# Step 4 of a mixture-of-experts stage: rows gathered whole and turned on TensorE, and two short products before layer one

**Trace summary.** One profiled execution on the slowest core, in us unless ns is written; L12 is line 12 of the kernel. 1 busy time (PEld: TensorE's weight loads), 2 busy tenths in 40 slices (PEclk: granted clock), 3 DMA queues, 4 the chain that ended last, 5 costly groups with the idle time before them and its releaser, 6 DMA issues.

```text
span 1325.1 us, 21916 instructions
## 1 busy us (share of the span) xinstructions
PE 1290.7 (97%) x7245; PEld 1119.9 (85%) x7245; DVE 880.6 (66%) x1584; ACT 728.5 (55%) x1166; POOL 549.0 (41%) x606
## 2 busy tenths in 40 slices
PE   6999999999999999999998999999999999999995
PEld 5888888888888888878987998998989889898994
DVE  6555455554555544567675787888878788787873
ACT  7888832323223232234653665767567676675771
POOL 3333322221122211234425753846648275473741
PEclk9999999999999999999998999999999999999998
DMA  9999854554455544367716858376753786662331
GB/s 360 404 380 387 308 198 121 142 103 122 128 127 135 130 102 128 103 179 200 211 17 201 261 136 247 74 198 182 225 148 64 222 267 184 206 177 48 63 58 24
DMA packets 143157, 230.97 MB, mean 174 GB/s; under 512 B 36160, under 2 KB 74816, under 8 KB 143088
## 3 DMA queue, kind: packets, MB, share of 16 engines
q1 hardware_dynamic: 119136, 175.50, 42.7%
q0 software_dynamic: 23952, 54.59, 16.9%
HBM read 257.79 MB, written 30.96 MB: 218 GB/s over the span
## 4 chain that ended last, share of the span: by engine, by line
PE 91%; DVE 4%; DMA 1%; issue 1%; ACT 1%; POOL 1%; SPq 0%; POOLq 0%; DVEq 0%; ACTq 0%
PE bank L1502 30%; PE bank L1504 29%; PE bank L1503 29%; PE bank L1539 1%; PE bank L1560 1%; PE bank L1511 1%; PE bank L1623 1%; DMA row_in<-adj_in 1%; DMA x_g<-xln,row_x 1%; PE bank L1651 1%; DVE w_lo L1269 0%; POOL x_g L726 0%; DMA x_in<-x_in 0%; DVE h_lo L1313 0%; ACT bank L996 0%
## 5 line engine op out<-in xcount | busy, mean ns | idle before, releaser
L1502 PE MATMUL bank<-zs,a_hi 128*128 128x512 f32 x676 | 268.6, 397 | 0.7 <-DVE a_lo L1105 0.7
L1504 PE MATMUL bank<-zs,a_lo 128*128 128x512 f32 x676 | 264.8, 392 | 0.0
L1503 PE MATMUL bank<-zs,a_hi 128*128 128x512 f32 x676 | 263.9, 390 | 0.0
L1502 PE MATMUL bank<-xe_hi,w_hi 128*128 128x256 f32 x832 | 234.1, 281 | 0.9 <-DVE xe_lo L1282 0.6
L1503 PE MATMUL bank<-xe_lo,w_hi 128*128 128x256 f32 x832 | 233.6, 281 | 0.0
L1504 PE MATMUL bank<-xe_hi,w_lo 128*128 128x256 f32 x832 | 233.6, 281 | 0.0
L726 POOL DMA_INDIRECT x_g<-xln,row_x x156 | 201.0, 1288 | 60.4 <-issue 37.2
L1105 DVE TENSOR_TENSOR a_lo<-a_raw,a_hi 128x512 fp32r<-128x512 f32 (+1 forms) x182 | 117.0, 648 | 123.8 <-ACT a_hi L944 122.9
L944 ACT ACTIVATE a_hi<-a_raw 128x512 fp32r<-128x512 f32 (+1 forms) x182 | 108.4, 597 | 152.3 <-PE bank L1504 137.7
L1502 PE MATMUL bank<-w_hi,h_hi 128*128 128x512 f32 x472 | 186.6, 395 | 4.9 <-DVE h_lo L1313 4.8
L979 ACT ACTIVATE w_hi<-w_raw 128x1024 fp32r<-128x1024 f32 x124 | 129.5, 1063 | 109.0 <-PE bank L1504 106.3
(11 more groups left out here) (222 smaller groups left out, 2221.1 us busy)
## 6 DMA issues: line engine op xcount, KB each, us to landing
w_raw<-we_in SPq DMA_DIRECT2D x248, 512.0 KB
row_in<-adj_in SPq DMA_DIRECT2D x52, 832.0 KB, 6.8
a_raw<-adj_t_in SPq DMA_DIRECT2D x156, 256.0 KB, 3.2
x_in<-x_in SPq DMA_DIRECT2D x52, 256.0 KB, 4.5
be_sb<-be_in POOLq DMA_DIRECT2D x31, 256.0 KB, 5.7
out_rows<-x_in POOLq DMA_DIRECT2D x26, 256.0 KB, 4.2
xln<-x_n POOLq DMA_DIRECT2D x26, 256.0 KB, 4.7
a_raw<-adj_t_in SPq DMA_DIRECT2D x26, 128.0 KB, 3.9
```

The costliest lines, as they stand in the source:

```text
L1502: pe.matmul(dst, a_h, b_h, start=start, stop=False)
L1503: pe.matmul(dst, a_h, b_l, start=False, stop=False)
L1504: return pe.matmul(dst, a_l, b_h, start=False, stop=stop)
```

**Old kernel.**

| what | us |
|---|---|
| median of 3 runs | 1326.53 |
| lowest and highest | 1325.59 and 1328.65 |
| the profiled execution | 1326.7 |
| its span, first to last instruction | 1325.1 |
| PE busy (share of the span) | 1290.7 (97%) |
| DVE busy | 880.6 (66%) |
| ACT busy | 728.5 (55%) |
| POOL busy | 549.0 (41%) |

**Reference program.**

```
gate = softmax(relu(n @ gw1 + gb1) @ gw2 + gb2);  top 2 of 8, softmax over the two
out  = sum over experts e of combine[:, e] * (gelu(n @ we1[e] + be1[e]) @ we2[e] + be2[e])
```

**Patch.** Two edits. Step 4, the first step of the table, moves from the quarter-row way to the whole-row way, on all engines that ask `by_pe`. And in PE's `step`, two products of 8 columns (bf16, `upper` as weights, a slice of `ones_bf` as the moving operand) are written to bank 0 in front of layer one of every large step; nothing reads their result.

```diff
 def by_pe(at):
-    return at < EARLY or SMALL[at - 1]
+    return at <= EARLY or SMALL[at - 1]
...
                 if st.small:
                     hidden_small(st)
                 else:
+                    for _ in range(2):
+                        pe.matmul(bank[0][:, 0:E], upper[:, :], ones_bf[:, 0:E], start=True, stop=True)
                     for k in range(HC):
                         hidden(st, k)
                 if nxt is not None and by_pe(nxt.at):
```

**Effect.** The edit saved 0.81% of the run time.

The changed kernel takes 1317.03 us (median of 6 runs, 1314.39 to 1319.23), the kernel before 1327.34 on the same chip (6 runs). The ratio is 0.9919 [0.9905, 0.9932], which is 9.0 to 12.6 us less of 1327.34. 0.8 of the 2.2 is the kernel before, whose median was 1326.53 when the forecast was made. The profiled execution is one of 1317.37 us.

The account below looks back on a forecast made before the run. PE was taken to bound the kernel, with 91% of the chain that ended last. 1326.7 less 5.5 (part 1) and 6.2 (part 2) is 1315.0, less 0.2 for the median gives 1314.8 us; range 1312.5 to 1325.3.

Parts of the forecast that it names:

- Part 1: Step 4 in whole rows: layer two of step 3 to step 4 takes 11.88 us against 17.38, 5.5 us gained.
- The cover that I costed at nothing: Step 3's `h_lo` quarter 2, wanted at 720.5, was assumed not delayed by step 4's weights; each us past would cost one.
- Part 2: Two short products before layer one: pace 0.1132 instead of 0.1178, 0.27 us a step net, 6.2 us over 23 steps.
- the products only cost: Rival, large steps: width sets the pace, so the products lose 3.5 us against 5.5 gained: 1324.5; chance 0.17.
- lost after 36 products: Rival, layer one: fast pace lasts only 36 of 96 products and just pays for the short ones: 1321.0; chance 0.10.
- third pace: Rival, every large step: layer one falls to 0.120 behind the short products, 8.5 us lost: 1329.5; chance 0.06.
- the rival by which the rows come as late as before: Before layer two of step 3: rows land at 720.5, PE stands from 714.1, 3.3 us lost: 1323.6; chance 0.04.
- the signs of being wrong: PE waiting for a gather or `h_lo`, pace 0.1178 or more behind short products, or new loop waits for `w_lo` or `xe_lo`.

Follow-up runs that it names:

- the rows alone: Changed kernel without the two short products, so only step 4 in whole rows: 1320.86 us, 0.9951 of the kernel before.
- the late turning: Changed kernel with step 4 back in quarter rows, which DVE turns behind quarter 3 of `h_rest` instead of quarter 1; short products stay: 1318.6 us, 0.993.
- the last experiment: Changed kernel with one short product, and DVE making step 2's last quarter of `h_lo` before the last part of the table: 1313.79 us, 0.9903.

**Why the prediction was right.**

**What bounds the kernel.** PE's stream and two places in it: both parts moved the time by about what they moved in PE's stream, and their ratios multiply to the whole.

**Part 1.** Forecast 11.88 us from layer two of step 3 (with the turning) to layer one of step 4, measured 11.90, twice (the whole change and the rows alone). The second gather was to start 3.74 after the list's issue; it did so after 3.75. That the rows landed by 710.4, 10.4 after the list's issue, can't be read: PE did not wait for them, which only says that they were there by 715.93. The mechanism, that `turn_rows` held `h_rest` back, is shown by the late turning: rows as late as before, and no gap in layer two of step 3. The weights were to leave 1.8 sooner; they left 4.78 after the list's issue in place of 6.68, 1.9 sooner. The cover that I costed at nothing was there, but not wide. ACT waits for the weights of step 4 (first line), and DVE's quarter 3 follows (second line):

```profile
719.62 1.06 ACT L969 ACTIVATE w_hi<-w_raw 128x1024 fp32r<-128x1024 f32 x1 [1.55 <-DMA w_raw<-we_in]
```

```profile
722.04 0.69 DVE L1313 TENSOR_TENSOR h_lo<-bank,h_hi 128x512 fp32r<-128x512 f32 x1
```

It is ready at 722.73 and wanted at about 716.82 + 0.09 + 36 x 0.227 = 725.1: 2.4 us to spare, of which the last experiment used up all.

**Part 2.** Forecast 0.27 a step, measured 22.19 - 21.95 = 0.24. Layer one with its two products takes 738.88 - 727.83 = 11.05, and 96 x 0.1178 = 11.31 before: 0.26, near the term as worked out. Layer two gives 0.02 back: 749.78 - 738.88 = 10.90, where it was 10.88. The two products cost what five showed: 0.07 for the two and 0.20 to the next. In step 2 the gain was swallowed, as forecast: its wait for DVE is 1.56 and was 1.25.

**Where the reason was too wide, and luck helped.** I carried the pace over from the earlier trace rows, because "the pattern is the same but for the count". Just the count is what matters there: two products at that very place do not change the pace. The forecast held since the change puts its two behind layer two, where one is enough. No row of before showed that case: that it came out is luck, and the chance of 0.17 for "the products only cost" was not too high. That rival is how the same two products behave four or five blocks later. The prediction also argued from "there is one such block". There were more: in step 0 of the kernel before, three in four of the products of layer one ran at the short pace with no short product in sight (last section), so the earlier trace rows alone could not show that short products choose it.

**The rivals.** The pace was not lost after 36 products: 94 distances average 0.1135. No third pace came up. PE did not stand for rows before layer two of step 3, so the rival by which the rows come as late as before fell too. Of the signs of being wrong, one showed faintly: a wait for `h_lo` of 0.04 us in the loop, at 1161.2; two products before block 4, which make the step longer and not shorter, have 0.11 at the same place, so it does not tell of the shorter step. Nor is the pace a function of the width alone at a full granted clock, as the Trainium skill's "TensorE: Matmul & The Clock Gate", section "Back-to-back issue gap", has it for an isolated product with N / 2.4 + 2.5 ns (109 ns for 256 columns, an estimate by that formula): the same product takes 113 or 118 here by what stood in front of it, and none of the runs met 109. For 1 to 64 columns that section gives a floor of about 25 ns; here it agrees, as the five short products follow one another at (777.01 - 776.87) / 5 = 28 ns, the first one's longer start included.

**What to carry to other kernels.**

Where one engine waits in the middle of a stage, look at what stands *ahead* of the awaited instruction on its producer's queue: moving the work that waits for a transfer behind the work that is wanted now won most of this gap even with the transfer as late as ever, until the next step met the same order. A repeated stream with two paces is worth a look at its first instructions, since one product of 0.04 us in front was worth 0.27 a step; but test count, type and place of it each by themselves, as neighbours that look alike (plain float32, four blocks later) only cost. And compare two profiles from a common point next to the change: here 2 us of scatter in the untouched first part hid a sixth of the gain.

**What was not expected of the hardware.**

Layer one has two steady paces at a granted clock of 1.00, 0.1133 and 0.1178 us, and keeps the one that it enters with across block boundaries, until something interrupts the stream. The means of 0.1134 and 0.1135 are the first of them too: behind one or two short products the first four or five distances are longer (0.115 to 0.122), then all are 0.113 to 0.114. Which pace it enters, by these runs:

| directly in front of the 256-column products | distance |
|---|---|
| layer two (512 columns) without a gap | 0.1178 |
| layer two, then one or two bf16 products of 8 columns | 0.1135 |
| layer two, then two such products in rounded float32 | 0.1134 |
| layer two, then two in plain float32 (four instructions) | 0.1178 |
| layer two, 0.1 us or 1.34 us late, then one or two in bf16 (one stream each) | 0.1178 and 0.1179 |
| 48 or 60 products of 256 columns at the long pace, then two in bf16 | 0.1178 and 0.1176 |
| 48 of the same, then five in bf16 | 0.1133 |

Lateness does not always lead to the long pace, nor does the short one need a short product. Step 0 of the kernel before, blocks 0 to 5, which PE entered from a wait:

```profile
625.14 0.38 PE L1502 MATMUL bank<-xe_hi,w_hi 128*128 128x256 f32 x1 [0.62 <-DVE xe_lo L1282]
625.36 0.28 PE L1503 MATMUL bank<-xe_lo,w_hi 128*128 128x256 f32 x1
...
630.59 0.28 PE L1504 MATMUL bank<-xe_hi,w_lo 128*128 128x256 f32 x1
...
631.00 0.28 PE L1503 MATMUL bank<-xe_lo,w_hi 128*128 128x256 f32 x1
...
633.59 0.28 PE L1504 MATMUL bank<-xe_hi,w_lo 128*128 128x256 f32 x1
```

Blocks 0 to 3 run at (630.59 - 625.36) / 46 = 0.1137, the short pace with its first distances; then PE is held up a little (two distances of 0.19 and 0.22), and blocks 4 and 5 run at (633.59 - 631.00) / 22 = 0.1177. The change touches none of this, yet in the changed kernel's trace blocks 4 and 5 run at the short pace: the distances ahead of and behind block 4's first product are 190 and 226 ns before, 190 and 222 after. Blocks 6 and 7 of the kernel before, entered from another wait, are at the short pace again. In the trace of the rows alone blocks 0 to 5 keep the long pace throughout. So the same instructions, in kernels that differ only further on, take either pace, and a single stream behind a wait, as in the table's fifth row, tells little. What is firm is the rest: in steps 2 to 31 all 24 large steps run at the long pace before, and all 24 at the short one after.

So neither bf16 nor the shape of the short product alone picks the pace; how the stream is entered does, perhaps by a few nanoseconds. What it is in the entry is open. The first wide product is followed after 0.19 to 0.20 behind short products of either outcome, so that is no sign. Other traffic is none either: the long pace stood at DMA shares from 0.28 to 1.06, the short one from 0.14 to 1.08. A weight load goes with every product and starts 2 to 5 ns behind the start of the product before it, at either pace. The one steady difference in the records is that at the long pace one load in three takes 192 ns, where the others, and the loads of a settled short pace, take 187 or 188; whether that is the cause or a mark of it was not tested.

A plain float32 product of 8 columns cost 0.18 us, as two instructions, where a bf16 one cost 0.03 to 0.04.
